# Gate projections by seven products of block sums instead of eight block products

### Which function is being tuned?

```python
xz = einsum('btd,ed->bte', x, Win)            # B=8, T=2048, D=1024
xi, z = split(xz, 2)                          # 2048 each
lam = exp(-8 * softplus(omega) * sigmoid(einsum('bti,ji->btj', xi, Wl) + bl))
v = einsum('bti,ji->btj', xi, Wv) + bv
def step(h, inp):                             # over t
    x_t, v_t, lam_t = inp
    Qh = h - 2 * v_t * (sum(v_t * h) / sum(v_t * v_t))
    return lam_t * Qh + (1 - lam_t) * x_t
x = layernorm(x + einsum('bti,di->btd', silu(z) * h, Wout))
x = layernorm(x + einsum('bsi,oi->bso', clip(round(x / scale)) * scale, wt - 1) + bias)
```

### What does the change do?

The gates are computed in quads: output features j and j + 1024, both halves of the contraction, and both 512-step halves of a half of time, as a 2 x 2 by 2 x 2 block product with seven products of block sums (Strassen's scheme). A quad has 7 products of 24 matmuls. The seven sums of xi and the seven of each weight block are made in float32, split into bf16 parts and stored to DRAM during the projections (VectorE adds, ScalarE copies to the high part, VectorE subtracts for the low part). The order of the projection tiles alternates between the halves of xi. The gate stage loads the sums of xi (seven tiles, once per half of time) and the sums of the weights (a ring of six tiles), and adds each product into the results from PSUM. The preparation of Wout and of the last weight moves from the projections to the gates, and the first chunks of the output stage start later against the gates.

```diff
+    EC = [p // 2 + 8 * (p % 2) for p in range(NIC)] + list(range(NIC, 2 * NIC))
...
+    t_xfr = [(), ()]
+    t_zfree = ()
+    t_xev = [(), ()]
+
+    def evac_in(p):
+        nonlocal t_zfree
+        s, ec = p % 2, EC[p]
         w = []
         for qt in range(4):
             c = slice(qt * 512, (qt + 1) * 512)
+            if p < NIC:
+                t = act(XF[s][:, c], pb[4 * s + qt][:, :], AF.Copy, (t_wmm[p],) + t_xfr[s])
             else:
+                t = act(ZOUT[:, c], pb[4 * s + qt][:, :], AF.Silu,
+                        (t_wmm[p],) + t_zfree + t_xfr[0])
+            free[4 * s + qt] = t
             w.append(t)
+        if p < NIC:
+            t_xev[s] = tuple(w)
+            t_xst[ec] = dma(d_xf[ec], XF[s][:, :], "so%d" % s, w)
         else:
+            t_zst[ec - NIC] = dma(d_z[:, :, ec - NIC, :].rearrange("c p t -> p c t"),
+                                  ZOUT[:, :].rearrange("p (c t) -> p c t", c=NCH), "sz", w)
+            t_zfree = (t_zst[ec - NIC],)
...
+    t_co = [None] * 8
+    co_next = 0
+    t_ts = [(), ()]
+    ts_next = 0
+    XSUM = ((2, 0, AL.subtract), (1, 3, AL.subtract), (0, 3, AL.add), (3, None, None),
+            (0, None, None), (2, 3, AL.add), (0, 1, AL.add))
+    WSUM = ((3, None, None), (0, None, None), (0, 3, AL.add), (0, 1, AL.add),
+            (2, 3, AL.add), (1, 3, AL.subtract), (2, 0, AL.subtract))
+
+    def sums(table, blk, width, view, store, ws):
+
+        nonlocal co_next, ts_next
+        last = []
+        for m, (a, b, op) in enumerate(table):
+            if b is None:
+                src, tw = blk[a], ws
+            else:
+                r = ts_next % 2
+                ts_next += 1
+                src = view(TS[r])
+                t = tt(src, blk[a], blk[b], op, ws + t_ts[r])
+                tw = (t,)
+            co_next += -co_next % width
+            k = co_next % 8
+            co_next += width
+            out = CO[:, k * D:(k + width) * D]
+            old = tuple(t_co[k:k + width]) + (t_xl[NDC - 1][-1], t_xh[NDC - 1][-1])
+            hi, lo = (out.rearrange("p (h a t) -> p a h t", a=2, t=TB)[:, i] for i in range(2))
+            t_h = act(hi, src, AF.Copy, tw + old)
+            t_l = tt(lo, src, hi, AL.subtract, (t_h,) + tw + old)
+            if b is not None:
+                t_ts[r] = (t_h, t_l)
+            t_s = store(m, out, "co%d" % k, (t_h, t_l))
+            t_co[k:k + width] = [t_s] * width
+            last += [t_h, t_l]
+        return tuple(last)
+
+    t_xc_st = {}
+
+    def sums_x(ic):
+        blk = [XF[k][:, :].rearrange("p (h b t) -> p h b t", h=2, b=2)[:, :, b, :]
+               for k in range(2) for b in range(2)]
+
+        def store(m, out, sem, ws):
+            t_xc_st[m, ic] = dma(d_xc[:, m, ic].rearrange("h p t -> p h t"),
+                                 out.rearrange("p (h t) -> p h t", h=2), sem, ws)
+            return t_xc_st[m, ic]
+
+        last = sums(XSUM, blk, 2, lambda b: b[:, :].rearrange("p (h t) -> p h t", h=2), store,
+                    t_xev[0] + t_xev[1])
+        t_xfr[0] = last + (t_xst[ic],)
+        t_xfr[1] = last + (t_xst[ic + 8],)
+
+    WJOBS = [(jc, kind, half) for jc in range(8) for kind in range(2) for half in range(2)]
+    t_graw = {}
+    t_gr_free = [(), ()]
+    t_wc_st = {}
+
+    def load_sums_w(n, buf):
+        jc, kind, half = WJOBS[n]
+        src = (d_wl, d_wv)[kind]
+        for r in range(2):
+            t_graw[n] = dma(GRAW[buf][:, 2 * r:2 * r + 2, :],
+                            src[jc + 8 * r].rearrange("p (b t) -> p b t", b=2)
+                            [:, :, half * TB:(half + 1) * TB], "lg%d" % buf,
+                            t_gr_free[buf] + (t_xfr[1] if buf else ()))
+
+    def sums_w(n, buf):
+        jc, kind, half = WJOBS[n]
+        one = "p (h t) -> p h t"
+        blk = [GRAW[buf][:, b:b + 1, :] for b in range(4)]
+
+        def store(m, out, sem, ws):
+            t = dma(d_wc[kind, jc, m][:, :, half * TB:(half + 1) * TB],
+                    out.rearrange("p (a t) -> p a t", a=2), sem, ws)
+            t_wc_st.setdefault((kind, jc, m), []).append(t)
+            return t
+
+        t_gr_free[buf] = sums(WSUM, blk, 1, lambda b: b[:, 0:TB].rearrange(one, h=1), store,
+                              (t_graw[n],))
...
+    WAT = {p: 2 if 16 < p < 26 and p % 2 else 1 for p in range(3, 30)}
+    BUFS = [0 if n < 14 else n % 2 for n in range(32)]
+    wdone = 0
+
+    def more_loads(p):
+
+        nonlocal wload
+        while wload < min(32, wdone + 2):
+            b = BUFS[wload]
+            if b in BUFS[wdone:wload] or (b and p <= NIC):
+                break
+            load_sums_w(wload, b)
+            wload += 1
+
+    wload = 0
     split_w(2)
     evac_in(0)
-    for ec in range(2, 2 * NIC):
-        evac_in(ec - 1)
-        if ec + 1 < 2 * NIC:
-            split_w(ec + 1)
-        if ec + 2 < 2 * NIC:
-            load_w(ec + 2)
+    for p in range(2, 2 * NIC):
+        evac_in(p - 1)
+        if p + 1 < 2 * NIC:
+            split_w(p + 1)
+        if p + 2 < 2 * NIC:
+            load_w(p + 2)
+        if p <= NIC and p % 2 == 0:
+            more_loads(p)
+            sums_x(p // 2 - 1)
+        for _ in range(WAT.get(p, 0)):
+            more_loads(p)
+            sums_w(wdone, BUFS[wdone])
+            wdone += 1
+        if p >= 3:
+            more_loads(p)
         t_dc = []
         for dc in range(NDC):
-            t_wmm[ec] = mm_in(ec, dc)
-            t_dc.append(t_wmm[ec])
-        if ec - 4 < NIC + NDC and ec >= 4:
-            prep(ec - 4)
+            t_wmm[p] = mm_in(p, dc)
...
+    def load_xc(h, m, part):
+        n = NDC // 2
+        if h:
+            ws = (t_xcmm[m],)
+        elif m == 0:
+            ws = tuple(t_co)
         else:
+            ws = (t_dcl[(m - 1) // 2 * 2 + part],)
+        c = slice(part * n, (part + 1) * n)
+        t_xc[h, m, part] = dma(
+            XC[m][:, :].rearrange("p (i t) -> p i t", i=NDC)[:, c, :],
+            d_xc[h, m, c].rearrange("i p t -> p i t"), "xc%d%d" % (m, part),
+            ws + tuple(t_xc_st[m, ic] for ic in range(c.start, c.stop)))
+
+    def load_wc(g):
+        qi, m = divmod(g, 7)
+        h, jc, kind = QUADS[qi]
+        r = g % RING
+        if g < RING:
+            ws = tuple(t_co) + (t_wh[2 * NIC - 1, 1], t_wl[2 * NIC - 1, 1]) + t_gr_free[1]
         else:
+            ws = (t_wcmm[g - RING],)
+        t_wc[g] = dma(WC[r][:, :], d_wc[kind, jc, m].rearrange("p a t -> p (a t)"), "wc%d" % r,
+                      ws + tuple(t_wc_st[kind, jc, m]))
+
+    def mm_prod(qi, m, hooks=None):
+        h, jc, kind = QUADS[qi]
+        g = 7 * qi + m
+        wt, xt = WC[g % RING], XC[m]
+        b = bank(qi, m)
         tok = None
+        for ic in range(NDC):
+            wh, wl = wt[:, ic * 128:(ic + 1) * 128], wt[:, D + ic * 128:D + (ic + 1) * 128]
+            x0 = ic * 2 * TB
+            for i, (lhs, off) in enumerate(((wh, 0), (wh, TB), (wl, 0))):
+                ws = ()
+                if i == 0 and ic % 4 == 0:
+                    ws = (t_xc[h, m, ic // 4],)
+                    if ic == 0:
+                        ws += (t_wc[g],) + free[b]
+                last = ic == NDC - 1 and i == 2
+                tok = pe(pb[b][:, :], lhs, xt[:, x0 + off:x0 + off + TB],
+                         ic == 0 and i == 0, last, ws, inc=last)
+            if last:
+                t_xcmm[m] = t_wcmm[g] = t_quad[qi, m] = tok
             if hooks:
+                hooks(m, ic)
+        return tok
+
...
+    def evac_quad(qi, m):
+
+        h, jc, kind = QUADS[qi]
+        b = bank(qi, m)
+        ps = pb[b][:, :]
+        d0, d1 = dest(qi)
+        lo, hi = slice(0, TB), slice(TB, H)
+        c11, c12, c21, c22 = d0[:, lo], d0[:, hi], d1[:, lo], d1[:, hi]
+        bias = (BL, BV)[kind]
+        b0, b1 = bias[:, jc:jc + 1], bias[:, jc + 8:jc + 9]
+        tok = t_quad[qi, m]
+
+        old = [(t_gst[p][2] if kind else t_gfree[p], t_gfree[p]) for p in range(2)]
+        if qi < 2:
+            old = [(t_in_pe,) + t_zfree] * 2
+
+        def last(out, sc, ws):
+            return dve(lambda e: e.scalar_tensor_tensor(out, ps, sc, out, AL.add, AL.add),
+                       (tok, t_con) + ws)
+
+        def first(one, two):
+            act(one, ps, AF.Copy, (tok,) + old[0] + old[1])
+            return act(two, ps, AF.Copy, (tok,))
+
+        if m == 0:
+            t = t_dst["a"] = first(c21, c11)
+        elif m == 1:
+            t = t_dst["b"] = first(c12, c22)
+        elif m == 2:
+            t_dst["c"] = tt(c11, ps, c11, AL.add, (tok, t_dst["a"]))
+            t = t_dst["d"] = tt(c22, ps, c22, AL.add, (tok, t_dst["b"]))
+        elif m == 3:
+            t_dst["e"] = last(c12, b0, (t_dst["b"],))
+            t = t_dst["c"] = tt(c11, c11, ps, AL.subtract, (tok, t_dst["c"]))
+        elif m == 4:
+            t_dst["f"] = last(c21, b1, (t_dst["a"],))
+            t = t_dst["d"] = tt(c22, c22, ps, AL.subtract, (tok, t_dst["d"]))
+        elif m == 5:
```

(398 more changed lines are left out.)

113 lines of the change are left out of this document (28 added, 85 removed).

### What does the profiler show before the change?

One profiled execution on the slowest core, in us unless ns is written; L12 is line 12 of the kernel. 1 busy time (PEld: TensorE's weight loads), 2 busy tenths in 40 slices (PEclk: granted clock), 3 DMA queues, 4 the chain that ended last, 5 costly groups with the idle time before them and its releaser, 6 DMA issues.

```text
span 2610.4 us, 30745 instructions; the slowest of 8 cores (2603.0 to 2610.4 us)
## 1 busy us (share of the span) xinstructions
PE 2562.2 (98%) x12272; PEld 1504.5 (58%) x12272; DVE 1239.4 (47%) x1431; ACT 625.1 (24%) x756; POOL 0.2 (0%) x4
## 2 busy tenths in 40 slices
PE   8999999999999999999999999999999989999997
PEld 6888888888844444444444444444445556666653
DVE  6222221111034454544445454454545578888886
ACT  3111112111123233232322323232232212222221
POOL 0000000000000000000000000000000000000000
PEclk9999999999999999999999999999999999999999
DMA  5233334443472534435257445525344996666641
GB/s 173 96 121 121 121 121 121 109 109 97 123 230 83 146 91 127 114 104 142 77 152 216 124 116 167 145 73 145 97 121 129 296 287 221 225 227 227 226 163 49
DMA packets 255981, 380.68 MB, mean 146 GB/s; under 512 B 8800, under 2 KB 205920, under 8 KB 232544
## 3 DMA queue, kind: packets, MB, share of 16 engines
q1 hardware_dynamic: 255840, 378.73, 48.1%
HBM read 242.38 MB, written 136.31 MB: 145 GB/s over the span
## 4 chain that ended last, share of the span: by engine, by line
PE 93%; DVE 3%; DMA 1%; SPq 1%; issue 1%; ACT 0%; DVEq 0%; ACTq 0%
PE pb L174 93%; SPq L192 1%; DVE W L195 1%; DVE W L636 1%; DMA XI<-xis 1%; DMA XRAW<-x_fm 1%; PE pb L178 0%; DVE STT L690 0%; DVE STT L691 0%; DVE OUT L750 0%; DVE Y L698 0%; DVE OUT L195 0%; DVE R L719 0%; DVE XT L195 0%; DVE R L195 0%
## 5 line engine op out<-in xcount | busy, mean ns | idle before, releaser
L174 PE MATMUL pb<-XI,GB 128*128 128x512 bf16 x6144 | 1332.4, 380 | 3.8 <-DMA XI<-xis 3.7
L174 PEld LDWEIGHTS pb<-XI,GB 128*128 128x128 bf16 x6144 | 601.7, 98 | 726.9 <-issue 8.6
L174 PE MATMUL pb<-WO,GHL 128*128 128x512 bf16 x1536 | 356.5, 379 | 1.3 <-ACT R L189 1.3
L174 PE MATMUL pb<-XH,WH 128*128 128x512 f32 x1024 | 277.0, 391 | 12.9 <-ACT XH L189 12.5
L174 PE MATMUL pb<-XL,WH 128*128 128x512 f32 x1024 | 275.4, 391 | 0.0
L174 PE MATMUL pb<-XH,WL 128*128 128x512 f32 x1024 | 274.8, 390 | 0.0
L174 PEld LDWEIGHTS pb<-WO,GHL 128*128 128x128 bf16 x1536 | 149.9, 99 | 151.7 <-issue 1.8
L174 PEld LDWEIGHTS pb<-XH,WH 128*128 128x128 f32 x1024 | 192.5, 188 | 55.8 <-issue 16.2
L189 ACT ACT_TABLE_LOAD x67 | 86.0, 1283 | 566.7 <-PE pb L174 559.3
L174 PEld LDWEIGHTS pb<-XH,WL 128*128 128x128 f32 x1024 | 193.2, 189 | 40.4
L174 PEld LDWEIGHTS pb<-XL,WH 128*128 128x128 f32 x1024 | 193.3, 189 | 40.2
(11 more groups left out here) (92 smaller groups left out, 1716.5 us busy)
## 6 DMA issues: line engine op xcount, KB each, us to landing
GRAW<-w_l SPq DMA_DIRECT2D x32, 1024.0 KB, 10.0
GRAW<-w_v SPq DMA_DIRECT2D x32, 1024.0 KB, 10.6
xis<-XOUT SPq DMA_DIRECT2D x16, 1024.0 KB, 5.5
zs<-ZOUT SPq DMA_DIRECT2D x16, 1024.0 KB, 6.9
XI<-xis SPq DMA_DIRECT2D x32, 512.0 KB, 11.3
ks<-GGE SPq DMA_DIRECT2D x32, 512.0 KB, 3.4
as_<-GRE SPq DMA_DIRECT2D x32, 512.0 KB, 5.1
ws<-GW SPq DMA_DIRECT2D x32, 512.0 KB, 6.5
```

What stands on the lines that cost most here:

```text
L174: return q.do("tensor", lambda e: e.matmul(out, lhsT, rhs, start=start, stop=stop), waits, inc)
```

### How fast was the old version?

| | before |
|---|---|
| time, median of 3 (lowest, highest) | 2612.21 us (2611.16, 2889.03) |
| profiled execution: its time, its span | 2612.16 us, 2610.4 us |
| TensorE busy | 2562.2 us (98%) |
| VectorE busy | 1239.4 us (47%) |
| ScalarE busy | 625.1 us (24%) |
| chain that ended last | TensorE 93%, VectorE 3%, DMA 1% |
| moved by DMA | 380.68 MB, mean 146 GB/s |
| granted TensorE clock, cores | 0.993 to 0.996 |

### Faster or slower?

Slower: a run takes 3.3% more time than it did.

The changed kernel takes 2698.86 us (2698.55 to 2698.97 over 4 runs) against 2612.21 us: a ratio of 1.0333, 95% interval 1.0313 to 1.0353, so 3.3% slower. The forecast was 2572 us, and the time lies outside its range.

What follows compares the result with a forecast made beforehand. The prediction took TensorE, busy 98% of the span, to bound the kernel. It summed 2612 - 167 (matmuls removed) + 105 (projection chain) + 22 (reload, first loads, output start) = 2572 us, range 2520 to 2630.

Steps and rivals of the forecast that it cites:

- 167 us out of the gates: Gates: 768 of 6144 matmuls leave TensorE's queue at 217 ns each, so 167 us go.
- the chain through VectorE and ScalarE: Projections: serial sums and splits delay TensorE's next tile, about 60 us per two tiles against 43.5; about 105 us come back.
- the chain may lag by one tile: Projections, tiles 4 to 16: the lag allowed absorbs one tile, some 20 us, of about 115 us.
- the part behind: Projections, tiles 17 to 25: they add about 10 us.
- The change to the second half of time: Gates, change of halves: reloading 14.7 MB of sums beside weights and stores overruns by some 10 to 15 us.
- The other gate waits: Gates: the first loads may cost 5 us.
- its later start: Output stage: starting later may cost 5 us.
- The forecast's way to a slower kernel: Projections at about 70 us for two tiles, half's reload 30 us: then 2650 us; slower by over 2% given 0.06.

### Why was the prediction wrong?

The main cause of the measured 3.3% is that work was moved from the gates into the projections as a chain that stands in front of TensorE's next tile: the projections grew from 715 to 841 us. With only the order inside that chain changed, the next sum's add issued ahead of this sum's subtract, the projections ended at 753 us and the kernel took 2612.4 us, level with the 2612.2 us of before. That one order is worth 86 us, as much as the whole net loss. The stages sum to the result: projections +126.0 us, gates -91.8 us, output +52.8 us, together +87.0 us. The forecast had about +105, -150 and +5, so of the 127 us between 2572 and 2699 us, 21 lie in the projections, 58 in the gates and 48 in the output stage.

1. The forecast took 167 us out of the gates, 768 matmuls at 217 ns: right in count. The matmuls' busy time fell from 1332.4 to 1182.2 us, 150 us; 5376 at the old 217 ns would be 1166 us. The other 16 us go with a lower granted clock behind waits (0.97 in the gates, 1.00 before), for which the forecast had no term.

2. The forecast saw the chain through VectorE and ScalarE and put two projection tiles at 60 us instead of 43.5 us. It charged 115 us up to tile 16, less some 20 us because the chain may lag by one tile, and 10 us for the tiles behind. (At 16.5 us a pair, 115 us are seven pairs; tiles 4 to 16 are six and a half.) The pace was right: from 178.70 to 477.82 us five pairs of tiles passed, 59.8 us each. The relief was there as well: the sums begin at tile 2, but the first wait for a split stands ahead of tile 6, counted from 0, and is short:

```profile
150.98 2.04 PE L179 MATMUL pb<-XH,WH 128*128 128x512 f32 x4 [3.57 <-ACT WH L194]
```

Tile 18 started at 512.1 us, where it had started at 411.1: 101 us late, close to the 95 charged so far. Mis-sized was the part behind, put at 10 us: the last 14 tiles took 25 us longer than before, as their windows show, first the kernel before, then the changed one.

```profile
411.10:715.40 304.30, 304.30 (x1344) 251.79 (x1342) 33.60 (x36) 45.22 (x72) 0.00 (x0) 1.00 0.42 109
```

```profile
512.09:841.30 329.21, 312.44 (x1344) 256.43 (x1344) 163.89 (x242) 117.34 (x197) 0.00 (x0) 0.97 0.88 240
```

Of these 25 us, 17 are idle time and 8 are slower matmuls. Over the whole stage, 104.6 us are waits for the split and 21 us are more busy time for the same 3072 matmuls.

3. The change to the second half of time, where the sums of xi are loaded anew, was forecast to overrun by 10 to 15 us. TensorE waited 30.6 us there for weight tiles, and with the second load of the sums left out it waited 2.7 us and the kernel fell by 30 us. Mechanism right, size less than half. The loads also start late: the queue, which issues in order, stood from 1442.9 to 1458.5 us at the store of a prepared part of Wout, whose source was still being loaded. With the reload left out that block was still there and the waits were no more than 2.7 us; the reload without the block was not tried.

4. The other gate waits were forecast at 5 us, for the first loads. Measured: 17.0 us at the start (11.7 for weight tiles, 5.3 for sums of xi), 7.8 us for weight tiles between 930 and 1420 us, and 11.2 us near the last quad, where TensorE waited for VectorE to add the products out of PSUM.

5. The step that failed worst is the output stage, put at 5 us for its later start without a reason and with no look at the chunk itself. It grew by 52.8 us. The change reorders a chunk: the gram product, which needs the state from VectorE's scan, now comes at once after the chunk before, ahead of the last product. VectorE needs 2.29 + 2.29 + 4.42 us and small steps, about 10 us, up to the state. In the kernel before, TensorE had the transposes, two blocks of the output product, the last product and three more blocks to do meanwhile, 10.4 us, and went on without a wait:

```profile
2302.66 2.28 DVE L195 TENSOR_TENSOR W<-W,pb 128x2048 f32<-128x2048 f32 x1
...
2312.73 3.81 PE L174 MATMUL pb<-A,K 128*128 128x129 f32 x32
```

In the changed kernel it has six blocks of 1.3 us and the transposes, about 8.4 us. So it waits 2.03 us in each chunk, and a chunk takes 34.71 us instead of 32.55, or 36.35 us where the gram product runs slower behind the wait:

```profile
2326.27 5.46 PE L179 MATMUL pb<-A,K 128*128 128x129 f32 x32 [2.03 <-DVE A L795]
```

With the last product issued ahead of the gram product the chunk took 33.49 us and the kernel 2674 to 2678 us. What is left above 32.55 us is a wait of 0.89 us for the input of the output product, which the changed kernel makes in the same chunk and the kernel before made one chunk ahead. The rest of the stage's loss lies mostly in the first chunks: before 2200 us TensorE waited 22.6 us for states, at 318 GB/s, while the first chunks' tiles were loaded (10.8 us in the first chunks of the kernel before). No run isolated that part.

The forecast's way to a slower kernel, a chain of 70 us for two tiles and 30 us at the change of halves, had the second part right and the first wrong; it had no term for the order of the output stage. With both orders changed, the sums' and the last product's, the kernel took 2584.82 us, 1.1% less than before.

### What carries over to other kernels?

When work leaves the busiest engine's queue or changes its place there, compare each chain that was hidden with the work that still covers it: here a scan of about 10 us had 10.4 us of matmuls over it before and 8.4 us after. Price a moved helper chain by its handoffs, not by its busy time (VectorE was 54% busy while it set the pace), and issue the next independent operation ahead of the one that waits for another engine. A saving in one stage should be checked by the stages' own boundaries, since the net here hides -92 beside +126 and +53 us.

### What did the hardware show that was not expected?

A waiting TensorE also ran slower. Around the longest wait for the weight split, these 54 us of the changed kernel show a granted clock of 0.84 on average between its levels of 1.2 and 2.4 GHz:

```profile
333.64 2.04 PE L179 MATMUL pb<-XH,WH 128*128 128x512 f32 x4 [15.77 <-ACT WH L194]
```

```profile
296.00:350.00 54.00, 38.23 (x161) 31.18 (x160) 28.55 (x35) 18.16 (x25) 0.00 (x0) 0.84 0.65 218
```

The four matmuls behind the wait of 15.77 us take 2.04 us, where four took 1.07 us before the wait. In the projections TensorE's busy time grew from 702.47 to 723.32 us for the same 3072 matmuls. Where the chain sets the pace, at 59.8 us for two tiles, this should cost nothing on top, which no run shows by itself. In the gates it does cost: with the second load of the sums left out, TensorE's busy time there fell by 7 us (1188.5 to 1181.3) beside its waits. The Trainium skill, page "TensorE: Matmul & The Clock Gate", section "Part 1: The HAM clock gate", says that the array's clock is gated to half when it has been idle; the trace agrees, with 2.04 against 1.07 us.

At the change of halves, from 1440 to 1530 us, the DMA engines were 93% busy and moved 283 GB/s with all eight cores running the same program:

```profile
DMA packets 19114, 25.45 MB, mean 283 GB/s; under 512 B 573, under 2 KB 10813, under 8 KB 19109
```

The Trainium skill, page "HBM Reference", section "Specifications (TRN2)", gives about 358 GB/s for a core. The mean measured here, with packets of 1.3 KB on average and mixed loads and stores, stayed below it, though it includes the time in which the queue was blocked and single slices of 2.25 us reached 408 GB/s. For a burst of this make the measured mean is the one to plan by.
